# A fused attention and feed-forward kernel: the causal stage multiplies by the values for two items at a time, adds the value bias on another engine, and writes its batch loop out

**Profiler page.** The page is one execution under the profiler, slowest core; times in us unless marked ns, Lnnn a source line. Parts: engine busy times, 40 slices in busy tenths (PEclk is TensorE's granted clock), DMA queues, the critical chain, the costliest instruction groups (busy, mean ns, idle before and its releaser), DMA issues. The chain is left out here.

```text
span 2772.2 us, 49225 instructions
## 1 busy us (share of the span) xinstructions
PE 2487.2 (90%) x16171; PEld 1361.9 (49%) x16171; DVE 1835.0 (66%) x4416; ACT 1498.3 (54%) x3327; POOL 613.6 (22%) x547
## 2 busy tenths in 40 slices
PE   1799999999999989999998499999999987999992
PEld 0444454444444445445553266666666654455451
DVE  3677777777776777777671366676666873467674
ACT  1056665665656647666567155666655223555551
POOL 3000020120301202112021222222122135354513
PEclk8689999999999999999999699999999998999996
DMA  3624442534243434424220300000000002233413
GB/s 90 91 52 66 79 80 53 101 63 79 64 70 79 64 63 94 75 44 86 47 52 21 114 16 9 16 16 9 16 14 10 1 10 95 84 81 80 94 41 84
DMA packets 125774, 159.64 MB, mean 58 GB/s; under 512 B 22792, under 2 KB 83509, under 8 KB 125416
## 3 DMA queue, kind: packets, MB, share of 16 engines
q1 hardware_dynamic: 116296, 141.53, 25.0%
q0 software_dynamic: 9216, 14.78, 2.7%
HBM read 105.05 MB, written 61.74 MB: 60 GB/s over the span
## 5 line engine op out<-in xcount | busy, mean ns | idle before, releaser
L621 DVE TENSOR_REDUCE m<-psS 128x1 f32<-128x512 f32 (+3 forms) x1536 | 809.4, 550 | 368.5 <-PE psS L834 287.4
L532 ACT ACTIVATE pf<-psT 128x512 f32<-128x512 f32 (+3 forms) x1536 | 685.6, 491 | 363.8 <-PE psT L846 250.9
L831 PE MATMUL psS<-ks,qs 96*128 96x512 bf16 (+3 forms) x1536 | 516.6, 341 | 46.3 <-DMA ks<-part_scratch 24.3
L843 PE MATMUL psT<-qs,ks 99*128 99x512 bf16 (+3 forms) x1536 | 500.3, 330 | 10.3 <-ACT pf L532 9.4
L813 PE MATMUL psO<-pf,vx 128*32 128x512 f32 (+3 forms) x3072 | 328.5, 500 | 1.3 <-ACT oT L472 0.6
L831 PEld LDWEIGHTS psS<-ks,qs 96*128 96x128 bf16 x1536 | 153.7, 100 | 292.4 <-DVE m L621 160.5
L1440 POOL TENSOR_TENSOR l_pn<-l_pr,l_rs 128x1024 f32<-128x1024 f32 x64 | 121.4, 1898 | 549.1 <-DVE l_rs L1637 549.1
L834 PE MATMUL psS<-mask_qk,ident_b 128*128 128x128 bf16 x1024 | 230.9, 226 | 0.0
L846 PE MATMUL psT<-mask_kq,ident_b 128*128 128x128 bf16 x1024 | 224.6, 221 | 0.0
L843 PEld LDWEIGHTS psT<-qs,ks 99*128 99x128 bf16 x1536 | 151.5, 99 | 124.8 <-ACT pf L532 49.5
L1408 POOL DMA_INDIRECT chosen_scratch<-h_xb,rowT x128 | 128.4, 1003 | 120.9 <-DVE h_xb L1798 77.1
(11 more groups left out here) (258 smaller groups left out, 4141.0 us busy)
## 6 DMA issues: line engine op xcount, KB each, us to landing
qs<-part_scratch SPq DMA_DIRECT2D x192, 128.0 KB, 6.3
ks<-part_scratch SPq DMA_DIRECT2D x192, 128.0 KB, 6.6
part_scratch<-qp SPq DMA_DIRECT2D x16, 768.0 KB, 3.6
part_scratch<-kp SPq DMA_DIRECT2D x16, 768.0 KB, 5.2
xin<-in_L_attn_x_dram SPq DMA_DIRECT2D x8, 1024.0 KB, 9.9
xres<-in_L_attn_x_dram SPq DMA_DIRECT2D x8, 1024.0 KB, 12.1
x_scratch<-xn SPq DMA_DIRECT2D x32, 256.0 KB, 2.2
l_xu<-x_scratch SPq DMA_DIRECT2D x16, 512.0 KB, 3.9
```

Of the source, the lines that this page charges most:

```text
L532: act.activation(pf[:, m % RING, h, 0:w], psT[:, n % 3, 0:w], ACT.Exp, scale=SCALE).then_inc(ex, 1)
L621: v.tensor_reduce(m2[:, i, j, c:c + 1], psS[:, n % 3, 0:w], AX.X, ALU.max).then_inc(mx, 1)
L831: last = pe.matmul(psS[:, n % 3, 0:w], qs[g1][0:QK_ROWS, i, P * j:P * j + P], ks[g1][0:QK_ROWS, i, a:a + w], start=True, stop=not diag)
L843: last = pe.matmul(psT[:, n % 3, 0:w], ks[hg][:, i, P * j:P * j + P], qs[hg][:, i, a:a + w], start=True, stop=not diag)
```

**Starting point.**

- median of 3 executions: 2779.27 us (2778.2 to 2781.03)
- the profiled execution's own time: 2773.91 us
- its span: 2772.2 us
- TensorE matmuls (PE): 2487.2 us busy, 90%
- VectorE (DVE): 1835.0 us, 66%
- ScalarE (ACT): 1498.3 us, 54%
- GpSimd (POOL): 613.6 us, 22%

**Computes.**

```python
def _L0_attn_ref(x, ln_g, ln_b, w_qkv, b_qkv, w_ent, b_ent, w_out, b_out):
    xn = (x - mu) / jnp.sqrt(var + 1e-06) * ln_g + ln_b
    qkv = xn @ w_qkv.T + b_qkv
    ...
    scores = jnp.einsum('bhqd,bhkd->bhqk', q, k) * scale
    scores = jnp.where(causal[None, None], scores, -jnp.inf)
    probs = jax.nn.softmax(scores / TEMP, axis=-1)
    gate = jax.nn.sigmoid(xn @ w_ent.T + b_ent)
    gate = jnp.clip(gate, 0.1, 2.0)[:, None, None, :, 0]
    probs = probs * gate
    out = jnp.einsum('bhqk,bhkd->bhqd', probs, v)
    out = out.transpose(0, 2, 1, 3).reshape(b, s, h)
    return (out @ w_out.T + b_out) * 0.1
x = _layernorm(x + _L0_attn_ref(x, ...), axis=-1)
x = _layernorm(x + _L0_ffn_ref(x, ...), axis=-1)
```

**Patch.**

- The three bias matmuls of each value piece are gone. VectorE adds the bias, spread over 128 partitions, while it takes the piece out of PSUM. The second head group's pieces have 128 columns instead of 129, since the gate's column is computed once.
- The exponential of the gate is taken by ScalarE four times a batch instead of eight. The gate's three small operations on VectorE run once a batch instead of once a piece. GpSimd multiplies the values by the gate, in two operations a batch, and a ScalarE copy of the values is gone.
- The multiplication by the values runs every second item, for two items at once, with a lag of two and three items, and pf has four buffers instead of three.
- The loop over batches 2 to 5 is written out.
- Some slots move by one to three beats.

```diff
-AV_LAG, AV_BEAT = 1, 2
-RING = 3
+AV_LAG, AV_BEAT = 2, 2
+RING = 4
...
-            with eng.Fori(2, B - 2) as b:
-                step(b, 0, True)
-                step(b, 1, True)
-            for b, hg in ((B - 2, 0), (B - 2, 1), (B - 1, 0), (B - 1, 1), (B, 0)):
+            for b, hg in [(b, hg) for b in range(2, B) for hg in range(2)] + [(B, 0)]:
                 step(b, hg, False)
...
+                    if f["vals"] and n == VX0_SLOT:
+
+                        need(pool, v_gate, 3 * (b + 2))
+                        need(pool, v_sum, 8 * (b + 1) + 4)
+                        pool.tensor_tensor(vx[0][:, :, :, 0:HD], vx[0][:, :, :, 0:HD],
+                                           gate[:, 3, :].unsqueeze(2).unsqueeze(3).to_broadcast([P, NT, HG, HD]),
+                                           ALU.mult).then_inc(vx_ok[0], 1)
+                    if f["main"] and hg == 0 and n == VX1_SLOT:
+
+                        need(pool, v_sum, 8 * (b + 1))
+                        need(pool, av, ITEMS * u)
+                        pool.tensor_tensor(vx[1][:, :, :, 0:HD], vst[:].rearrange("p t (h d) -> p t h d", d=HD),
+                                           gate[:, 3, :].unsqueeze(2).unsqueeze(3).to_broadcast([P, NT, HG, HD]),
+                                           ALU.mult).then_inc(vx_ok[1], 1)
...
-                        v.tensor_scalar(gate[:, 1, :], gate[:, 0, :], 1.0, None, ALU.add).then_inc(v_gate, 1)
-                        need(v, v_gate, 2 * e + 1)
-                        v.reciprocal(gate[:, 2, :], gate[:, 1, :]).then_inc(v_gate, 1)
...
+                            v.tensor_tensor(vx[0][:, 2 * t:2 * t + 2, :, 0:HD], vs.rearrange("p t (h d) -> p t h d", d=HD),
+                                            bv[:, 0, :].rearrange("p (h d) -> p h d", d=HD).unsqueeze(1).to_broadcast([P, 2, HG, HD]),
+                                            ALU.add).then_inc(v_sum, 1)
...
-                        for c in range(PARTS):
-                            pe.matmul(o, ones_row[:], bvp[:, c, g, :], start=c == 0, stop=False)
+                        C = P if g else P + 1
                         for kt in range(KT):
-                            last = pe.matmul(o, xnT[:, kt, tok:tok + P], wv[:, kt, g, :], start=False, stop=kt == KT - 1)
+                            last = pe.matmul(psM[:, C * part:C * part + C], xnT[:, kt, tok:tok + P], wv[:, kt, g, 0:C],
+                                             start=kt == 0, stop=kt == KT - 1)
...
-                    if h == AV_BEAT and (f["main"] if m >= AV_LAG else f["tail"]):
-                        pu, pm = item_back(u, m, AV_LAG)
-                        values(pu, pm, hg if m >= AV_LAG else 1 - hg)
+                    if h == AV_BEAT and m % 2 == 1 and (f["main"] if m > AV_LAG else f["tail"]):
+                        for lag in (AV_LAG + 1, AV_LAG):
+                            pu, pm = item_back(u, m, lag)
+                            values(pu, pm, hg if m > AV_LAG else 1 - hg)
```

More of the change, by code:

```diff
@@ L71, in causal_attention @@
         mask_kq = sb("mask_kq", [P, P], BF16)
-        ones_row = sb("ones_row", [1, P], BF16)
         wqk = sb("wqk", [P, KT, 2 * H])
         wv = sb("wv", [P, KT, 2, P + 1])
-        bv = sb("bv", [1, 2, P + 1])
-        bvr = sb("bvr", [1, 2, P + 1])
-        bvp = sb("bvp", [1, PARTS, 2, P + 1], BF16)
+        bv = sb("bv", [P, 2, P])
+        bg = sb("bg", [P, 1])
         wo = sb("wo", [P, KT, H])
@@ L111, in causal_attention @@
         vst = sb("vst", [P, NT, P])
-        gate = sb("gate", [P, 4, 2])
+        gate = sb("gate", [P, 4, NT])
         m2 = sb("m2", [P, HG, NT, 2])
@@ L147, in causal_attention @@
         v_gate = sem("v_gate")
-        v_clip = sem("v_clip")
-        v_gated = sem("v_gated")
-        v_cp = sem("v_cp")
+        v_sum = sem("v_sum")
+        vx_ok = [sem(f"vx{g}_ok") for g in range(2)]
         pj_ps = sem("pj_ps")
@@ L186, in causal_attention @@
         FIRST = 3 * KT + 4
-        WEIGHTS = 2 * (2 * KT + 2) + KT + 1 + ROUTES
+        WEIGHTS = 2 * KT + KT + 1 + 1 + KT + 1 + ROUTES
         S_ITEMS = [(j, c, a, w) for j in range(NT) for c, (a, w) in enumerate(s_chunks(j))]
@@ L192, in causal_attention @@
         ITEMS = NQD * NCH
-        M1_SLOT = 6
+        M1_SLOT = 7
         XT_SLOT = (9, 12, 15, 18)
-        PJ_SLOT = {0: (21, 27, 33, 39), 1: (9, 15, 21, 27)}
-        AT_SLOT = (48, 51, 54, 57)
+        PJ_SLOT = {0: (23, 28, 33, 39), 1: (9, 15, 20, 26)}
+        AT_SLOT = (48, 51, 55, 58)
         Y_SLOT = (66, 71, 76, 81)
-        V_SLOT = (36, 41, 46, 51, 65, 70, 75, 80)
-        OT_SLOT = {0: {45: 3, 60: 0, 86: 1, 89: 2}, 1: {33: 3, 56: 0, 62: 1, 85: 2}}
-        M0_SLOT = {0: 63, 1: 59}
+        V_SLOT = (36, 41, 47, 52, 65, 71, 76, 81)
+        GATE_SLOT, VX0_SLOT, VX1_SLOT = 55, 64, 10
+        OT_SLOT = {0: {45: 3, 61: 0, 87: 1, 90: 2}, 1: {32: 3, 55: 0, 61: 1, 85: 2}}
+        M0_SLOT = {0: 63, 1: 58}
         M0_CHAIN = BEATS // 2 + 1
@@ L222, in evac_of @@
             if kind == "v":
-                return v_gated, 8 * (b + 1) + k + 1
+                return v_sum, 8 * (b + 1) + k + 1
             if kind == "xt":
@@ L304, in _ @@
                     sp.dma_start(wv[:, kt, g, 0:P], w_qkvT[rows, 2 * H + P * g:2 * H + P * g + P]).then_inc(w_in, 16)
-                    sp.dma_start(wv[:, kt, g, P:P + 1], w_ent[:, rows].rearrange("a p -> p a")).then_inc(w_in, 16)
-                sp.dma_start(bv[:, g, 0:P], b_qkv[2 * H + P * g:2 * H + P * g + P].rearrange("(a p) -> a p", a=1)).then_inc(w_in, 16)
-                sp.dma_start(bv[:, g, P:P + 1], b_ent.rearrange("(a p) -> a p", a=1)).then_inc(w_in, 16)
+            for kt in range(KT):
+                sp.dma_start(wv[:, kt, 0, P:P + 1], w_ent[:, P * kt:P * kt + P].rearrange("a p -> p a")).then_inc(w_in, 16)
+            sp.dma_start(bv[:].rearrange("p g c -> p (g c)"), b_qkv[2 * H:3 * H].rearrange("(a n) -> a n", a=1).to_broadcast([P, H]))\
+              .then_inc(w_in, 16)
+            sp.dma_start(bg[:], b_ent.rearrange("(a n) -> a n", a=1).to_broadcast([P, 1])).then_inc(w_in, 16)
             for kt in range(KT):
@@ L472, in step @@
                             act.activation(oT[:, c, :], psO[:], ACT.Copy).then_inc(o_cp, 1)
[L473 to L479, removed]
-                        k = V_SLOT.index(n - 2)
[L481 to L486, removed]
+                    if f["vals"] and n - 2 in V_SLOT[0:4]:
+                        k = V_SLOT.index(n - 2)
+                        need(act, v_ps, 8 * (b + 1) + k + 1)
+                        need(act, v_gate, 3 * (b + 1))
+                        need(act, bias_ok, 1)
+                        act.activation(gate[:, 0, 2 * k:2 * k + 2], psM[:, 0:2 * (P + 1)].rearrange("p (t c) -> p t c", t=2)[:, :, P], ACT.Exp, bias=bg[:, 0:1],
+                                       scale=-1.0).then_inc(gate_exp, 1)
                     if f["pre"] and n - 1 in XT_SLOT:
@@ L541, in _ @@
             v.memset(m2[:], -3e38).then_inc(consts_v, 1)
-            v.memset(ones_row[:], 1.0).then_inc(consts_v, 1)
-            v.wait_ge(consts_v, 6)
+            v.wait_ge(consts_v, 5)
             def moments(e, t):
@@ L642, in step @@
                         need(v, w_in, 16 * WEIGHTS)
[L643 to L649, removed]
+                        v.tensor_scalar(bg[:], bg[:], -1.0, None, ALU.mult).then_inc(bias_ok, 1)
                         v.tensor_scalar(bo[:], bo[:], 0.1, None, ALU.mult).then_inc(bo_ok, 1)
@@ L653, in step @@
                         k = V_SLOT.index(n - 2)
-                        e = 8 * (b + 1) + k
-                        need(v, gate_exp, e + 1)
-                        need(v, v_gated, e)
-                        v.tensor_scalar(gate[:, 1, :], gate[:, 0, :], 1.0, None, ALU.add).then_inc(v_gate, 1)
-                        need(v, v_gate, 2 * e + 1)
-                        v.reciprocal(gate[:, 2, :], gate[:, 1, :]).then_inc(v_gate, 1)
-                    if f["vals"] and n - 3 in V_SLOT:
-                        k = V_SLOT.index(n - 3)
-                        e = 8 * (b + 1) + k
-                        g, t = divmod(k, 4)
[L665 to L668, removed]
+                        g, t = divmod(k, 4)
@@ L669, in step @@
+                        C = P if g else P + 1
+                        need(v, v_ps, 8 * (b + 1) + k + 1)
+                        if k < 4:
+                            need(v, gate_exp, 4 * (b + 1) + k + 1)
+                        vs = psM[:, 0:2 * C].rearrange("p (t c) -> p t c", t=2)[:, :, 0:P]
                         if g == 0:
                             need(v, av, ITEMS * u)
-                            v.tensor_tensor(vx[0][:, 2 * t:2 * t + 2, :, 0:HD], src.rearrange("p t (h d) -> p t h d", d=HD),
-                                            gate[:, 3, :].unsqueeze(2).unsqueeze(3).to_broadcast([P, 2, HG, HD]),
-                                            ALU.mult).then_inc(v_gated, 1)
-                        else:
-                            need(v, v_cp, b + 1)
```

(33 more changed lines are left out.)

**Estimate beforehand.** TensorE was taken to bound the causal stage. Savings of 40 us (bias matmuls), 31 (pairs) and 16 (loop), some 87, less 10 to 15 taken back for VectorE, gave 2704 us, range 2668 to 2742 us.

**Outcome.** Change in run time: -4.2%.

The changed kernel takes 2661.61 us (median, 2660.85 to 2665.84), the kernel before beside it 2780.15 us. The ratio is 0.9577, with a 95% interval of 0.9561 to 0.9594. The profiled execution has a span of 2664.1 us.

What follows compares the result with a forecast made beforehand.

Steps and rivals of the forecast that it cites:

- TensorE bounds the stage, so what leaves its stream shortens it: Causal stage: TensorE, busy 188.79 of 200 us, sets the time; removing its work shortens the stage until another engine takes over.
- The start, which the sum put at nothing: Stretch ahead of the causal stage's first unit: the prediction named no saving there.
- Three turns of the loop, 10 to 22 us: Batch loop's turns: TensorE stands 3.38 us each, plus up to 4 us more each from the clock; middle 16 us.
- 128 pieces at 0.26 to 0.37 us, 33 to 47 us: Value pieces: dropping bias matmuls saves 0.26 us each, plus about 0.11 for value matmuls following one-row matmuls; middle 40 us.
- Pairs give 19 to 42 us, and VectorE takes 10 to 15 back: Value products: 192 pairs save 0.1 to 0.22 us each, middle 31; VectorE's reduced slack costs 10 to 15 us.
- The rival of the forecast: Paired value products starve VectorE and ScalarE; TensorE waits 0.6 us a pair, 115 us more, some 2807 us; slower: chance 0.05.

**Why the forecast had the direction right and the size wrong.**

The forecast was 75 us less: 40 for the bias matmuls, 31 for the pairs and 16 for the loop, with 10 to 15 taken back. Its lowest time, 2668 us, is 111 us less, about the sum of the three highest prices with nothing taken back. Measured were 118.5.

The main cause of the 118.5 us is TensorE's time for the value bias. With the value part of the change alone the kernel took 2705.7 us, 72.6 less than the kernel before. With only the three one-row bias matmuls of each value piece left out it took 2720.14 us, 58.1 less. The written-out loop alone gave 34.9 us (2743.39), and pairing, measured by taking it out of the changed kernel (2683.32 against 2661.61), 21.7 us.

Two steps failed: the sum had no term for the start of the stage, and it priced the loop at half of what it cost.

- **"TensorE bounds the stage, so what leaves its stream shortens it": right.** Outside the loop a batch lost 6.5 us with the value part alone, when its busy time lost 5.9.
- **The start, which the sum put at nothing: the first step that failed.** Ahead of the first unit (half a batch, eight heads) the kernel before ran at half clock from 112 to 143 us, with VectorE busy for 76% of the time. The changed kernel began its first unit 17.2 us earlier (143.7 against 160.9 us), the kernel with the value part alone 22.7 us earlier. With full-height bias matmuls it was 12.8 us and with none 12.3; the mean clocks in that stretch were 0.79, 0.78, 0.88 and 0.67 in the order named. At most 6.4 of the 12.8 us are the matmuls' own time, even at half clock. That the clock makes the rest is inferred from these rows; which gap or matmul decides it was not separated. The 10.4 us by which the value part beats the kernel without bias matmuls there are due to its other parts together.
- **"Three turns of the loop, 10 to 22 us": the second step that failed.** With the loop alone written out the kernel was 34.9 us faster. The stands were priced rightly (10.0 us in all), but the loop cost four batches 7.4 to 8.3 us each, 31.0 us together. Of these 14.6 us are busy time of the same matmuls at a lower clock, half of it in stretches away from the turn, and 6.4 us are waits. The comparison of a looped with an unlooped batch (180 against 172.4 us) stood in the trace before and would have given it. The Trainium skill, "Runtime: NRT & Kernel Launch", section "Instruction fetch mechanics", says that a taken branch out of the fetched window must wait for its target page; the three stands of 3.2 to 3.4 us with no releaser agree with it. No run here shows the fetch itself.
- **"128 pieces at 0.26 to 0.37 us, 33 to 47 us": the size about right, at the top of the range, and in part by luck.** With the bias matmuls alone left out a batch outside the loop lost 5.8 us, 0.36 us a piece, 46 us for 128. The forecast missed the 0.10 us that TensorE stands ahead of a one-row matmul, which nine of the 16 pieces of a batch show (0.91 us before, 0.50 or a little less after; behind a product or a wait it is 0.82 and 0.55). And it put 0.11 us down to following one-row matmuls, where the rows show 0.05: full-size value matmuls behind a product take the same 0.55 us without any one-row matmul. The two errors nearly cancel. The rest of the value part gave 0.7 us more a batch.
- **"Pairs give 19 to 42 us, and VectorE takes 10 to 15 back": right in the changed kernel, by its net.** Pairing saved TensorE 0.24 us a pair, 46 us in all, above the range; 21.7 us arrived, near the 19 that the two middles leave. The way there was another: five stretches of 3.4 us at half clock, some 8.5 us in time, are there without pairing and not with it. By this estimate the net without the clock's help is nearer 13.
- **But pairing by itself gives nothing.** Put alone into the kernel before it took 2785.62 us against 2778.28. TensorE's named waits in a batch outside the loop rose from 5.8 to 10.0 us, and the clock fell to 0.99; batches 1 and 6 outside the loop took 2.0 us more and 0.1 less than before, the four in the loop 10.0 more together. In the changed kernel pairing adds 2.2 us of waits a batch and the clock stays at 1.00. The rival of the forecast, a starved VectorE and full buffers behind it, was real there, at 2.2 us of waits for its maxima in a batch; it never came near the 115 us that I had set for it.

What stays open: whether the written-out loop, the moved slots or the shorter hold of the shared bank make pairing pay; pairs with the loop written out and nothing else were not run. The parts don't add up exactly. The value part and the written-out loop gave 107.5 us as two single changes, and the changed kernel without pairing is 96.2 us faster than the kernel before (2779.5 less 2683.32). The traces account for most of the 11 us: with the value part in, the loop costs 27.6 us and not 31.0, and the half-clock stretches of the kernel without pairing make its batches 2 to 6 together some 6 us longer than unlooped batches of the kernel with the value part alone. Its batch 1 takes the same 165.8 to 165.9 us in both, so the longer lag by itself costs nothing there.

**What to carry to other kernels.**

Price a foreign shape in a TensorE stream by the distance from the end of the normal work before it to the start of the normal work after it, never by its own duration, and do so at each kind of place where it stands: a piece of 0.50 us of products held this stream for 0.91 us behind a score matmul, and leaving the bias out gave 0.41 us there and 0.27 behind a value product. If a bias must be summed in the array, give it full height; if another engine empties the bank anyway, let that engine add it. Read a loop's price by comparing a looped with an unlooped pass over the same work, not by the stand at its turn. And look at the start of a stage by itself: 17.2 of the 107.8 us that the stage got shorter came off before its first unit.

**What was not expected of the hardware.**

- Three bf16 matmuls of 129 columns held TensorE longer with one row of operands than with 128: a piece behind a score matmul took 0.91 against 0.67 us, and the whole kernel 2779.5 against 2736.97 us. The Trainium skill, "TensorEngine Tiling (Array Packing)", section "Key Properties", says that a change of the tiling mode drains the engine. The rows agree: there is 0.09 to 0.10 us of standing ahead of a one-row matmul and ahead of a product in 32-column tiles, none ahead of full-size fp32 matmuls, and a second product in the same tiles costs 0.24 us less. That the standing is a drain, no row shows.
- The clock fell in the loop where TensorE had hardly stood. The looped batch without any stand at its end ran at a mean clock of 0.97 and took 7.8 us more than the same batch written out, which ran at 1.00. Inside it TensorE stood for 1.3 us behind VectorE at about 1182 us, and the next 7 us ran at half clock, as the windows of the kernel before show; the written-out batch has the same wait of 1.3 us and keeps the full clock. What decides between them, no run shows.

```profile
core 0: us, PE busy (x) PEld busy (x) DVE busy (x) ACT busy (x) POOL busy (x), PEclk, DMA share, GB/s
1176.00:1183.00 7.00, 5.66 (x55) 3.01 (x53) 6.29 (x18) 3.27 (x9) 0.00 (x0) 1.00 0.67 76
1183.00:1190.00 7.00, 7.00 (x31) 3.50 (x31) 3.90 (x13) 2.87 (x6) 0.00 (x0) 0.51 0.02 6
1190.00:1197.00 7.00, 7.00 (x53) 3.48 (x53) 5.29 (x21) 3.61 (x8) 1.75 (x2) 1.00 0.00 0
```

- A gain can vanish into the clock and the waits: pairing saves TensorE 5.8 us a batch, and put in alone it made an unlooped batch 2.0 us longer.
- A change can also win by the clock what it doesn't win in the stream. The changed kernel without pairing ran 3.4 us at half clock in each of batches 2 to 6, behind a wait of 1.4 us for ScalarE. With pairing that wait is 0.9 us and the clock stays at 1.00. Batch 1 has the wait of 1.4 us too and keeps its clock, so the wait alone doesn't decide it.
